# Converting five tiles of the transposed product on GpSimd, a third output buffer, and a new order of work on every engine

## The diff under test

GpSimd gets its own `keep_prod_t` and calls it for tiles 18 to 22; VectorE keeps the other twenty. The buffers `res` become three. Every engine's list of calls and the numbers of the banks of PSUM are laid out anew; the work of the lists is otherwise the same, but for GpSimd's and VectorE's five calls. The core of the diff, with the ends of the lists of four engines (the DMA queue's and the earlier parts are left out):

```diff
+RB = 3
...
+KP_POOL = (18, 19, 20, 21, 22)
...
-        res = sb("res", [P, 2, E], F32)
+        res = sb("res", [P, RB, E], F32)
...
-                free(act, S[f"out{t % 2}"], 16 * (t // 2))
+                free(act, S[f"out{t % RB}"], 16 * (t // RB))
...
+                if t == KP_POOL[-1] + 1:
+                    dve.wait_ge(S["ptt_ready"], t)
...
+            def keep_prod_t(t):
+
+                pool.wait_ge(S[f"turned{t % 2}"], 16 * (t // 2 + 1))
+                if t == KP_POOL[0]:
+                    pool.wait_ge(S["ptt_ready"], t)
+                n = tile_rows(t)
+                whole = ptt[:, t % TB, :, 0:n]
+                pool.tensor_copy(whole, whole.bitcast(I16)).then_inc(S["ptt_ready"], 1)
```

The end of VectorE's list:

```diff
             product(21, 0, 3)
-            keep_prod_t(18)
-            product(21, 1, 0)
+            product(21, 1, 5)
...
-            keep_prod_t(19)
             scale_product(22)
...
-            keep_prod_t(20)
             scale_product(23)
...
-            keep_prod_t(21)
             scale_product(24)
-            keep_prod_t(22)
             keep_prod_t(23)
             keep_prod_t(24)
```

More of the change, by code:

```diff
@@ new lines, in _ @@
+            turn_out(1, 4)
+            pe.wait_ge(S["exp_ready"], 17)
+            turn_out(2, 3)
+            compress(3, 1)
+            pe.wait_ge(S["ln1t_ready"], 14)
+            turn_heads(1, 5)
+            pe.wait_ge(S["v_ready"], 3)
+            turn_heads(2, 0)
+            scores_t(3, 2, 4)
+            pe.wait_ge(S["aot_ready"], 1)
+            project_global(1, 7)
+            project_global_values(1, 3)
+            pe.wait_ge(S["sh_read"], 5)
+            project_out(0, 2)
+            project_out(1, 1)
@@ new lines, in _ @@
+            score(5, 1, 7)
+            pe.wait_ge(S["exp_ready"], 23)
+            score(5, 2, 1)
+            pe.wait_ge(S["exp_ready"], 24)
+            scores_t(4, 4, 5)
+            pe.wait_ge(S["exp_ready"], 25)
+            scores_t(4, 5, 0)
+            pe.wait_ge(S["s_read"], 27)
+            weigh(3, 0, 6)
+            pe.wait_ge(S["exp_ready"], 26)
+            score(5, 3, 3)
+            weigh(3, 1, 6)
+            pe.wait_ge(S["s_read"], 28)
+            weigh(4, 0, 7)
+            score(5, 4, 5)
@@ new lines, in _ @@
+            pe.wait_ge(S["sg_ready"], 1)
+            pe.wait_ge(S["sg_ready"], 2)
+            up(1, 1, 2, 5)
+            pe.wait_ge(S["prod_ready"], 1)
+            score(8, 0, 6)
+            pe.wait_ge(S["prod_ready"], 2)
+            score(8, 1, 0)
+            pe.wait_ge(S["sg_ready"], 3)
+            score(8, 2, 7)
+            pe.wait_ge(S["sg_ready"], 4)
+            scores_t(6, 0, 2)
+            pe.wait_ge(S["zt_ready"], 3)
+            scores_t(6, 1, 1)
+            weigh(5, 1, 3)
@@ new lines, in _ @@
+            pe.wait_ge(S["ot_ready"], 8)
+            turn_out(6, 3)
+            pe.wait_ge(S["zt_ready"], 4)
+            down(0, 0)
+            pe.wait_ge(S["prod_ready"], 6)
+            turn_out(7, 7)
+            embed_low(14, 6)
+            pe.wait_ge(S["exp_ready"], 45)
+            pe.wait_ge(S["exp_ready"], 46)
+            up(3, 0, 5, 4)
+            pe.wait_ge(S["dn_read"], 1)
+            embed_high(15, 0)
+            pe.wait_ge(S["s_read"], 52)
+            turn_shifts(9, 2)
+            pe.wait_ge(S["h_ready"], 15)
@@ L1314, in _ @@
-            project_out(9, 7)
-            down(4, 2)
-            pe.wait_ge(S["ot_ready"], 10)
-            turn_out(9, 6)
+            up(5, 0, 0, 4)
+            pe.wait_ge(S["ln1t_ready"], 15)
+            project_qk(8, 1)
+            pe.wait_ge(S["prod_ready"], 10)
+            project_qk(9, 5)
+            pe.wait_ge(S["h_ready"], 17)
+            up(5, 1, 2, 6)
+            pe.wait_ge(S["ot_ready"], 9)
+            turn_out(8, 3)
+            pe.wait_ge(S["sg_ready"], 11)
+            compress(4, 0)
@@ new lines, in _ @@
+            pe.wait_ge(S["sg_ready"], 12)
+            project_v(4, 2)
+            pe.wait_ge(S["prod_ready"], 11)
+            scores_t(9, 5, 4)
+            pe.wait_ge(S["rest_ready"], 9)
+            turn_heads(8, 1)
+            embed_high(17, 3)
+            pe.wait_ge(S["prod_ready"], 12)
+            embed_high(18, 6)
+            pe.wait_ge(S["exp_ready"], 55)
+            weigh(9, 0, 7)
+            embed_low(17, 3)
+            weigh(9, 1, 7)
+            pe.wait_ge(S["cg_ready"], 5)
@@ L1318, in _ @@
+            down(3, 0)
+            pe.wait_ge(S["aot_ready"], 9)
+            turn_out(9, 1)
+            pe.wait_ge(S["rest_ready"], 10)
+            down(4, 5)
+            project_out(9, 4)
+            pe.wait_ge(S["v_ready"], 5)
+            turn_ln1(16, 2)
+            embed_high(19, 7)
+            embed_low(18, 6)
             pe.wait_ge(S["dn_read"], 4)
-            embed_high(19, 0)
+            turn_heads(9, 0)
+            pe.wait_ge(S["h_ready"], 18)
+            down(5, 3)
             pe.wait_ge(S["dn_read"], 5)
-            turn_heads(9, 2)
+            project_out(10, 5)
@@ L1406, in _ @@
-            down(7, 3)
-            weigh(10, 1, 1)
+            up(8, 1, 2, 1)
+            embed_low(20, 6)
+            pe.wait_ge(S["v_ready"], 6)
+            scores_t(10, 0, 5)
+            pe.wait_ge(S["prod_ready"], 17)
+            scores_t(10, 1, 3)
+            pe.wait_ge(S["grest_ready"], 6)
+            project_qk(10, 0)
+            pe.wait_ge(S["gv_ready"], 3)
+            scores_t(10, 2, 7)
+            pe.wait_ge(S["sg_ready"], 18)
+            scores_t(10, 3, 2)
+            embed_low(21, 4)
@@ new lines, in _ @@
+            pe.wait_ge(S["exp_ready"], 57)
+            scores_t(10, 4, 5)
+            pe.wait_ge(S["exp_ready"], 58)
+            scores_t(10, 5, 3)
+            pe.wait_ge(S["exp_ready"], 59)
+            project_qk(11, 7)
+            pe.wait_ge(S["exp_ready"], 60)
+            down(6, 2)
+            pe.wait_ge(S["exp_ready"], 61)
+            down(7, 5)
+            pe.wait_ge(S["exp_ready"], 62)
+            weigh(10, 0, 3)
+            pe.wait_ge(S["rest_ready"], 11)
+            turn_z(9, 0)
@@ new lines, in _ @@
+            pe.wait_ge(S["s_read"], 69)
+            down(9, 6)
+            pe.wait_ge(S["exp_ready"], 63)
+            score(13, 4, 0)
+            pe.wait_ge(S["sh_read"], 13)
+            scores_t(11, 2, 4)
+            pe.wait_ge(S["rest_ready"], 14)
+            score(13, 5, 7)
+            pe.wait_ge(S["s_read"], 70)
+            score(14, 0, 2)
+            pe.wait_ge(S["dn_read"], 10)
+            score(14, 1, 6)
+            pe.wait_ge(S["s_read"], 71)
+            score(14, 2, 0)
+            pe.wait_ge(S["exp_ready"], 64)
@@ L1536, in _ @@
-            scores_t(13, 3, 2)
-            pe.wait_ge(S["sh_read"], 15)
-            scores_t(13, 4, 4)
-            pe.wait_ge(S["ot_ready"], 12)
-            turn_out(11, 0)
+            compress(6, 2)
+            pe.wait_ge(S["exp_ready"], 68)
+            down(10, 3)
+            pe.wait_ge(S["exp_ready"], 69)
+            turn_ln1(23, 5)
+            pe.wait_ge(S["exp_ready"], 70)
+            embed_high(24, 6)
+            pe.wait_ge(S["dn_read"], 11)
+            turn_shifts(14, 3)
+            pe.wait_ge(S["exp_ready"], 71)
@@ new lines, in _ @@
+            weigh(12, 0, 4)
+            embed_low(24, 6)
+            weigh(12, 1, 4)
+            scores_t(13, 0, 7)
+            pe.wait_ge(S["ln1t_ready"], 24)
+            turn_out(11, 5)
+            turn_out(12, 0)
+            pe.wait_ge(S["sh_read"], 15)
+            scores_t(13, 1, 3)
+            pe.wait_ge(S["h_ready"], 25)
+            scores_t(13, 2, 6)
+            scores_t(13, 3, 4)
+            pe.wait_ge(S["v_ready"], 7)
+            scores_t(13, 4, 1)
+            pe.wait_ge(S["exp_ready"], 73)
@@ new lines, in _ @@
+            up(12, 0, 6, 2)
+            pe.wait_ge(S["pr_ready"], 17)
+            up(12, 1, 3, 4)
+            pe.wait_ge(S["zt_ready"], 14)
+            score(16, 0, 5)
+            pe.wait_ge(S["pr_ready"], 18)
+            pe.wait_ge(S["dn_read"], 12)
+            up(13, 0, 7, 0)
+            pe.wait_ge(S["sg_ready"], 25)
+            score(16, 1, 6)
+            pe.wait_ge(S["s_read"], 85)
+            scores_t(15, 0, 5)
+            pe.wait_ge(S["sg_ready"], 26)
+            scores_t(15, 1, 3)
@@ new lines, in _ @@
+            weigh(16, 1, 5)
+            pe.wait_ge(S["exp_ready"], 99)
+            weigh(17, 0, 6)
+            pe.wait_ge(S["exp_ready"], 100)
+            score(19, 2, 7)
+            pe.wait_ge(S["ao_ready"], 16)
+            score(19, 3, 3)
+            pe.wait_ge(S["s_read"], 99)
+            turn_shifts(18, 1)
+            weigh(17, 1, 6)
+            pe.wait_ge(S["s_read"], 100)
+            turn_z(15, 2)
+            pe.wait_ge(S["sh_read"], 19)
+            down(12, 1)
+            pe.wait_ge(S["sg_ready"], 30)
@@ new lines, in _ @@
+            keep_ln1t(11, 1)
+            x_high(14)
+            keep_ln1t(12, 5)
+            keep_out(1, 4)
+            exp(3, 0, 3)
+            keep_out(2, 1)
+            keep_ln1t(13, 5)
```

(181 more changed lines are left out.)

2634 lines of the change are left out of this document (1184 added, 1450 removed).

## What the kernel has to compute

```python
h = patchify(x) @ W.T + b                                   # 768 -> 256
h = h + attn(layernorm(h))                                  # local 128 columns, compressed global 128 columns, gated
h = h + ffn(layernorm(h))

def act_quant(x):                                           # per row
    scale = 127.0 / clip(max(abs(x), axis=-1), 1e-05)
    return clip(round(x * scale), -128, 127) / scale
def bitlinear(x, w): return act_quant(x) @ weight_quant(w).T
def ffn(x):
    gate = silu(bitlinear(x, w_gate))                       # 256 -> 1024
    up = bitlinear(x, w_up)                                 # 256 -> 1024
    return bitlinear(gate * up, w_down)                     # 1024 -> 256
```

## Baseline

| | |
|---|---|
| median of 3 runs | 353.54 us |
| the profiled execution, its own time | 354.96 us |
| its span (slowest core, core 5) | 353.2 us |
| span of the cores | 345.6 to 353.2 us |
| TensorE busy | 317.9 us (90%) |
| VectorE busy | 267.1 us (76%) |
| ScalarE busy | 242.8 us (69%) |
| GpSimd busy | 203.2 us (58%) |

### One profiled run, no edit

How to read it: one execution, slowest core, us unless ns; L and a number is a source line. 1 busy time by engine, 2 the same in 40 slices (tenths; PEclk the granted TensorE clock), 3 DMA queues, 4 the chain that set the end, 5 groups by cost and what they waited for, 6 DMA issues and landing times. The chain is left out here.

```text
span 353.2 us, 9494 instructions; the slowest of 8 cores (345.6 to 353.2 us)
## 1 busy us (share of the span) xinstructions
PE 317.9 (90%) x3248; PEld 248.6 (70%) x3248; DVE 267.1 (76%) x732; ACT 242.8 (69%) x502; POOL 203.2 (58%) x427
## 2 busy tenths in 40 slices
PE   0799699999999899999989998999999999769664
PEld 0798698888878577878966876889766766634233
DVE  1479657987388899848598797825889997889790
ACT  2356433337737899998579995456679999748672
POOL 7137849957176632378959597633865021678223
PEclk9999969999999999999999999999999999869898
DMA  7995973653535332238823399634245213402353
GB/s 140 268 330 187 166 246 71 145 84 105 126 74 117 72 74 35 60 90 149 169 63 63 85 171 124 62 72 101 53 90 71 46 49 61 92 0 59 77 125 76
DMA packets 57457, 37.55 MB, mean 106 GB/s; under 512 B 37074, under 2 KB 53442, under 8 KB 57026
## 3 DMA queue, kind: packets, MB, share of 16 engines
q1 hardware_dynamic: 57410, 36.95, 49.4%
HBM read 15.02 MB, written 3.21 MB: 52 GB/s over the span
## 5 line engine op out<-in xcount | busy, mean ns | idle before, releaser
L2642 DVE TENSOR_REDUCE nmax<-bank 68x2 f32<-68x392 f32 (+2 forms) x104 | 57.2, 591 | 7.1 <-PE bank L708 3.2
L827 PE MATMUL bank<-w_up,zt 128*128 128x512 bf16 (+1 forms) x200 | 52.6, 403 | 2.7 <-ACT zt L2047 1.3
L1991 ACT ACTIVATE pt<-bank 128x392 f32<-128x392 f32 (+2 forms) x112 | 45.8, 479 | 11.6 <-PE bank L743 7.7
L604 PE MATMUL bank<-w_hi,x_hi 128*128 128x256 f32 (+1 forms) x150 | 40.5, 305 | 10.8 <-ACT x_hi L1901 10.8
L2515 DVE TENSOR_TENSOR prod<-bank,sg 128x512 f32<-128x512 f32 (+1 forms) x50 | 32.7, 683 | 10.8 <-ACT sg L2058 10.8
L607 PE MATMUL bank<-w_lo,x_hi 128*128 128x256 f32 (+1 forms) x150 | 38.4, 291 | 0.0
L604 PEld LDWEIGHTS bank<-w_hi,x_hi 128*128 128x128 f32 (+1 forms) x150 | 29.6, 197 | 11.4 <-ACT x_hi L1901 11.1
L827 PEld LDWEIGHTS bank<-w_up,zt 128*128 128x128 bf16 (+1 forms) x200 | 18.8, 102 | 25.3 <-issue 8.5
L3374 POOL TENSOR_TENSOR x_lo<-xt,x_hi 128x768 fp32r<-128x768 f32 (+1 forms) x18 | 32.0, 1785 | 6.5 <-ACT x_hi L1901 5.3
L2058 ACT ACTIVATE sg<-bank,au 128x512 f32<-128x512 f32 (+1 forms) x50 | 32.9, 689 | 3.5 <-PE bank L827 3.0
L3402 POOL TENSOR_TENSOR res<-res,h 128x256 f32<-128x256 f32 (+1 forms) x25 | 18.3, 736 | 29.0 <-ACT res L2077 28.8
(11 more groups left out here) (176 smaller groups left out, 912.4 us busy)
## 6 DMA issues: line engine op xcount, KB each, us to landing
xt<-in_x SPq DMA_DIRECT2D x21, 384.0 KB, 4.7
qs<-part SPq DMA_DIRECT2D x48, 98.0 KB, 3.7
ks<-part SPq DMA_DIRECT2D x48, 98.0 KB, 3.8
out<-res SPq DMA_DIRECT2D x24, 128.0 KB, 1.9
gqs<-gpart SPq DMA_DIRECT2D x24, 49.0 KB, 2.4
gks<-gpart SPq DMA_DIRECT2D x24, 49.0 KB, 2.3
prod<-in_ffn_gate SPq DMA_DIRECT2D x1, 1024.0 KB, 10.9
pr_room<-in_ffn_up SPq DMA_DIRECT2D x1, 1024.0 KB, 14.0
```

The source lines that it names most:

```text
L604: mm(o, x_hi[:, t % XB, k, 0:n], w_hi[:, k, :], start=(k == 0), stop=False)
L827: m = mm(bank[b][0:n, :], zt[:, t % 2, k, 0:n], w_up[:, k, c:c + HALF], start=(k == 0), stop=(k == 1))
L1991: act.activation(dst, src, ACT.Exp, scale=HD ** -0.5).then_inc(S["exp_ready"], 1)
L2642: dve.tensor_reduce(o, i, AX_X, ALU.max, negate=True).then_inc(S["s_read"], 1)
```

## Measured

The edit saved 0.74% of the run time.

| | before | after |
|---|---|---|
| time of the executions compared | 353.43, 353.54 us | 350.76, 350.83, 351.01 us |
| ratio, 95% interval | | 0.9926 (0.9897 to 0.9955) |
| the profiled execution, its own time | 354.96 us | 351.01 us |
| its span (slowest core) | 353.2 us | 349.2 us |
| span of the cores | 345.6 to 353.2 us | 346.6 to 349.2 us |

The medians over all four executions are 360.93 us before and 371.61 us after the change, since two of the four before and three of the four after were slow ones (in those three the cores of one die ran at a lowered clock), and every ratio here leaves slow executions out. The change makes the kernel 0.74% faster, about 2.6 us, which is "within 2%".

What follows compares the result with a forecast made beforehand. The prediction took TensorE as the bound up to 300 us and no engine as full at the end. Gains of 2.1 + 0.15 - 1, about 1.2 us, plus 1 us for TensorE's gaps, gave 351.3 us, range 346 to 357 us.

Steps and rivals of the forecast that it cites:

- within 2%: Whole kernel: the predicted case that its time changes by no more than 2% either way, given a chance of 0.83.
- Up to 300 us the kernel is bound by TensorE, and a new order can't remove work from it there.: Stages up to 300 us: TensorE busy 39.16 of 40 us in a typical one, so reordering removes no work there.
- VectorE loses 2.1 us ahead of tile 24's maximum, so up to 2.1 us come off the end.: End phase: five conversions of 0.415 us leave VectorE ahead of tile 24's product and maximum, saving up to 2.1 us.
- GpSimd pays 1.2 to 2.2 us for each, and about 1 us is given back.: End phase: GpSimd's five conversions cost 6 to 11 us; those queued behind tile 20's residual give back about 1 us.
- The third buffer gains 0.15 us at the very end.: Kernel end: ScalarE's store waits of 1.66 and 0.52 us vanish, but only 0.15 us is gained.
- The new order may close part of TensorE's gaps from 320 to 340 us: From 320 to 340 us: TensorE's gaps total 3.8 us, and the new order was credited with 1 us.
- The total: Whole kernel: the predicted time of 351.3 us, from about 1.2 us gained at the end plus 1 us for gaps.
- The rival: Down projections: five GpSimd conversions of 2.2 us in a row cost 9 us, about 360 us total; no separate chance given.

## Looking back

### Why the prediction was nearly right in time and wrong in its reason

The main cause of the measured gain of 0.74% is one wait near 40 us. In the kernel before, TensorE waited 2.06 us there on all eight cores for tile 6's normalised rows, and its granted clock then fell to 1.2 GHz, for 3.4 us on five cores and 6.8 us on three; on the slowest core 16 matmuls took 3.71 us in place of 1.92. The new order puts the factors of those rows (four GpSimd instructions on one column) ahead of a longer GpSimd call that only feeds a later transfer, and the wait is gone. With that exchange alone, and nothing else of the change, the kernel before ran at 0.9932 (0.9893 to 0.9971) of its time; the whole change at 0.9926 (0.9897 to 0.9955). So the exchange is enough for a gain of this size. That the whole change makes its gain by nothing else isn't shown. It keeps a smaller fall of the clock a few us later, on six of eight cores behind a wait of 0.98 us, and a part of its gain comes from a smaller spread of the cores: in the new order (run with all conversions on VectorE) the slowest and the fastest core lay 3.5 us apart in place of 6.9 us, with the one exchange 7.0 us.

- **"Up to 300 us the kernel is bound by TensorE, and a new order can't remove work from it there."** This is the step that failed. It was read from one stage (39.16 of 40 us busy, clock 1.00) and taken for all. The page before shows the exception: its sixth slice, 44 to 53 us, has a clock of 6 tenths in a row of nines, and the window from 40 to 50 us shows TensorE busy for 7.76 of 10 us at 0.66. No work was removed, but idle time and time at half the clock were: tile 0's output projection, at 94 us before, ended 3.4 us earlier with the one exchange and 3.9 us earlier with the whole change. With each engine's calls of the first 62 us put back into their old order and the rest as after the change, the wait came back and the ratio rose to 1.0046.
- **"VectorE loses 2.1 us ahead of tile 24's maximum, so up to 2.1 us come off the end."** This term was mis-sized. Of the five conversions three stood ahead of tile 24's product and a fourth ahead of its maximum; the fifth came behind. And VectorE's freed time was hardly on the path: the product of tile 24 began 1.5 us behind its up projection before and 1.6 us after, and the maximum ended 4.24 and 4.19 us behind it. With all conversions on VectorE in the new order it ended 4.50 us behind, so the move was worth 0.3 us there. In the times it can't be seen: that kernel ran at 0.9917 (0.9888 to 0.9945). Off-loading an engine that is busy for 17.73 of 20 us gains only where the chain of waits passes through the work taken off.
- **"GpSimd pays 1.2 to 2.2 us for each, and about 1 us is given back."** It was 1.038 us each, 5.2 us in all, just below the range: the estimate started from another instruction, 0.555 us for 256 columns, and four times the columns took less than twice as long. TensorE waited 2.4 us for the conversions of tiles 21 and 22, as feared, but the last tile didn't: its last conversion began 8.54 us behind its up projection before and 8.46 us after. So the 1 us isn't seen either.
- By the Trainium skill, "GPSIMD Engine Reference", section 3.1 "Elementwise — side-by-side cycle accounting", a body of at most two operations runs at 1.03 cycles per element, at 1.2 GHz, which makes an estimate of 0.88 us for 1,024 columns without the fixed part; the trace has 1.038 us with it, which fits.
- **"The third buffer gains 0.15 us at the very end."** ScalarE's waits for stores are gone, and the last scaling now waits for TensorE. It wasn't tried alone; nothing in the traces asks for more than the 0.15 us.
- **"The new order may close part of TensorE's gaps from 320 to 340 us", 1 us.** It closed none there: from tile 24's output projection to the end of its up projection a core took 30.2 us before and 30.4 us after (medians).
- **Not in the sum: the end of the new kernel is slower.** From tile 24's up projection to the end of its down projection it took 10.0 us before and 11.1 us after. The last down projection took 1.88 us at the lower clock on all eight cores, against 1.03 us on seven of the eight before, which makes 0.85 us; the last conversion took 0.57 us beside a GpSimd addition in place of 0.29 us.
- **The total**, 351.3 us against 350.8 to 351.0 us, came out close by luck: 1.2 us of a gain at the end and 1 us for gaps between 320 and 340 us, of which the traces show next to nothing, stand in for 2.6 us made elsewhere. The rival, 360 us by five conversions in a row, did not happen.

Left open: whether the same exchange undone in the new kernel would take its whole gain (it was undone only together with the rest of the old start, in a kernel whose joint costs 1.1 us of TensorE's time by itself); what in the new order brings the cores closer together; and why the kernel before with the new order of the first 62 us alone was slower, at 1.0100. TensorE waits 1.91 us there for VectorE at 70 us, which shows where the lead goes and not why that order asks for the work so late.

### What to carry to other kernels

Before calling a stretch bound by an engine, go through it slice by slice for its busy time and its granted clock: behind one slice at 6 tenths of the clock in a row of nines lay 0.7% of the time, and five conversions moved to another engine gave nothing that the times show. In an in-order list, a tiny operation that feeds the busiest engine (here four GpSimd instructions on a single column) belongs ahead of a long one that only feeds a later transfer. Time taken off a busy engine counts only on the path of the last tile: here tile 24's maximum ended 4.2 us behind its up projection both before the change and after it. And when a change lays all orders anew, test it by single exchanges in the old kernel; a joined kernel needs a control, as renumbering the banks cost 2.5% by itself.

### What the runs showed of the hardware

- In the kernel before, a wait of 2.06 us and one of 0.73 us, with 0.5 us of work between them, were followed by 6.8 us at 1.2 GHz, from 42.7 to 49.5 us on core 5. On all eight cores the clock fell 0.0 to 2.4 us behind the end of the longer wait, for 3.4 or 6.8 us. With only the wait of 0.73 us left the clock stayed at 2.4 GHz there on all eight. In the new kernel waits of 0.2 and 0.98 us, with 0.4 us of work between them, were followed by 3.4 us at 1.2 GHz on six cores, and on the other two the clock stayed at 2.4 GHz. By the Trainium skill, "TensorE: Matmul & The Clock Gate", section "What's actually happening", the clock is set by how busy the engine has been recently and knows these two states; the traces agree.
- GpSimd's smallest instructions stretched beside some of VectorE's long ones. The addition on one column (L3293) took 1.17 us and ended at 39.30 us, just after VectorE's 1.49 us instruction from SBUF to SBUF that ended at 39.25 us; the power (L3296) took 1.00 us beside VectorE's cast. Issued earlier, next to VectorE's reduction, the same two took 0.19 and 0.55 us, and the four factors 1.17 us in place of 2.59. So the exchange took 1.8 us of waiting behind the low part and 1.4 us of this off the factors.
- The Trainium skill, "SBUF — State Buffer", section "SBUF: two separate sides", says that the port pair that VectorE and GpSimd share is an exclusive lock for a whole instruction, so that the other blocks, and that on VectorE's side it is taken by the two-port modes or by two inputs from SBUF. The pairs of rows fit: nothing stretched beside the reduction, which took 2.25 us for 2,048 columns, but beside the instructions that took 1.49 and 0.70 us for as many. Which mode an instruction ran in the trace doesn't show.
- The cores drifted apart in the first 15 us: tile 1's conversion began between 10.2 and 14.5 us before the change, and between 9.9 and 11.3 us after. That spread alone doesn't set the end. With the new order of the first loads in the kernel before, tile 1's conversion began within 1.0 us on all cores and their spans still lay 6.0 us apart; with the old loads in the new kernel it began 4.3 us apart and the spans lay 4.1 us apart.
